# Loading the next head pair's stacks in eight parts between the shift rows, and the residual from ScalarE's queue

## What was changed

The eight DMAs of a whole stack become eight groups of eight DMAs, each of one chunk of 512 columns, placed in SyncE's program in steps 2, 10, 18, ... 58 of the pair. All of them wait for the same event, the last score read of the pair before. The waits of TensorE and of the end count the larger number of DMAs. The reload of x, issued by SyncE as the last pair began, is issued by ScalarE in the first step of that pair. The two loads ahead of the loop (pairs 0 and 1) are as they were.

```diff
+        def load_residual(eng):
+            for c in range(C):
+                eng.dma_start(tiles(x_sb, c), tiles(x_v, c)).then_inc(xres_in, 16)
...
             for s in range(-PROLOGUE, NS + TAIL):
                 if s in shift_at:
                     send_shift(shift_at[s])
-                if 0 < s < NS and step_of[STEPS[s][0]] == s and STEPS[s][0] % C == 0:
-
-                    p = UNITS[STEPS[s][0]][0]
-                    sp.wait_ge(score_read, exp_slot[s - 1] + 2)
-                    if p + 1 < NP:
-                        load_stack(p + 1, stack_in[(p + 1) % 2])
-                    else:
-                        for c in range(C):
-                            sp.dma_start(tiles(x_sb, c), tiles(x_v, c)).then_inc(xres_in, 16)
+                p = UNITS[STEPS[s][0]][0] if 0 <= s < NS else 0
+                if p and p + 1 < NP and (s - step_of[p * C] - 2) % 8 == 0 and s < step_of[p * C] + 8 * C:
+                    at = (s - step_of[p * C]) // 8
+                    sp.wait_ge(score_read, exp_slot[step_of[p * C]])
+                    load_stack(p + 1, stack_in[(p + 1) % 2], at, at + 1)
...
                     exponentials(s, 0)
                     exponentials(s, 1)
+                    if s == step_of[(NP - 1) * C]:
+                        load_residual(act)
...
                 if u % C == 0 and t == 0 and b == 0 and p:
-                    pe.wait_ge(stack_in[p % 2], (p // 2 + 1) * STACK_DMAS * 16)
+                    pe.wait_ge(stack_in[p % 2], (1 + p // 2 * C) * STACK_DMAS * 16)
```

More of the change, by code:

```diff
@@ L425, in _ @@
                 sp.wait_ge(shift_in[b], NU // 2 * 64)
-                sp.wait_ge(stack_in[b], NP // 2 * STACK_DMAS * 16)
+                sp.wait_ge(stack_in[b], (1 + (NP // 2 - 1) * C) * STACK_DMAS * 16)
         @block.gpsimd
```

## What the kernel has to compute

```python
def attention(x):                                   # causal, H = 16 heads
    q, k, v = (proj(W, b) for W, b in ((Wq, bq), (Wk, bk), (Wv, bv)))
    scores = einsum('bhqd,bhkd->bhqk', q, k) * scale
    scores = where(causal, scores, -100000.0)
    return einsum('bhqk,bhkd->bhqd', softmax(scores), v) @ Wo + bo

def ffn(x):
    return relu(x @ W1 + b1) @ W2 + b2

x = x + layernorm(attention(layernorm(x)))
x = x + layernorm(ffn(layernorm(x)))
```

## Where the time went without the edit

| | |
|---|---|
| median of 3 runs | 2100.04 us (2083.95 to 2103.38) |
| profiled execution | 2087.61 us, span 2085.9 us |
| mean granted TensorE clock | 0.935 |
| TensorE busy | 1829.1 us (88%) |
| VectorE busy | 1563.3 us (75%) |
| ScalarE busy | 1352.9 us (65%) |
| GpSimd busy | 311.2 us (15%) |
| chain that ended last, by line | L848 26%, L775 21%, DMA qs<-shift 11%, L795 10% |

### Its profile

The page is one execution under the profiler, slowest core; times in us unless marked ns, Lnnn a source line. Parts: engine busy times, 40 slices in busy tenths (PEclk is TensorE's granted clock), DMA queues, the critical chain, the costliest instruction groups (busy, mean ns, idle before and its releaser), DMA issues.

```text
span 2085.9 us, 41264 instructions
## 1 busy us (share of the span) xinstructions
PE 1829.1 (88%) x16576; PEld 871.2 (42%) x16576; DVE 1563.3 (75%) x1891; ACT 1352.9 (65%) x2702; POOL 311.2 (15%) x631
## 2 busy tenths in 40 slices
PE   6832999979996999899969998999699999979997
PEld 5711333323442333334423333343233333458886
DVE  6541999978785999687859996878599877457764
ACT  3311677868774888587748885877488888734443
POOL 5202100001120000001200000012000000224433
PEclk9955999999997999899979997999799999989999
DMA  6740000100010001000100010002000200000000
GB/s 220 225 110 39 2 1 2 31 32 2 3 39 24 2 2 36 27 2 2 40 23 2 2 37 26 2 2 42 22 2 2 82 2 2 2 1 20 20 20 21
DMA packets 31028, 61.15 MB, mean 29 GB/s; under 512 B 4936, under 2 KB 20680, under 8 KB 29320
## 3 DMA queue, kind: packets, MB, share of 16 engines
q1 hardware_dynamic: 26440, 55.19, 9.1%
q10 hardware_dynamic: 4416, 3.55, 0.6%
HBM read 37.10 MB, written 20.97 MB: 28 GB/s over the span
## 4 chain that ended last, share of the span: by engine, by line
PE 70%; DMA 12%; DVE 7%; ACT 5%; SPq 4%; issue 2%; POOL 0%; DVEq 0%; ACTq 0%
PE ps L848 26%; PE ps L775 21%; DMA qs<-shift 11%; PE ps L795 10%; DVE mx L1050 3%; PE ps L912 3%; PE ps L930 3%; ACT prob L616 3%; PE ps L828 2%; SPq L395 2%; DMA qk_parts<-parts 2%; PE ps L715 1%; PE ps L786 1%; ACT acc_s L622 1%; PE ps L898 1%
## 5 line engine op out<-in xcount | busy, mean ns | idle before, releaser
L1050 DVE TENSOR_REDUCE mx<-ps 128x2 f32<-128x1024 f32 (+3 forms) x1152 | 1287.6, 1135 | 349.4 <-PE ps L795 218.5
L616 ACT ACTIVATE prob<-ps 128x512 f32<-128x512 f32 (+3 forms) x2304 | 1168.5, 561 | 479.3 <-PE ps L775 452.9
L775 PE MATMUL ps<-qs,ks 50*128 50x512 f32 (+3 forms) x2304 | 618.4, 485 | 149.4 <-DMA qs<-shift 134.1
L848 PE MATMUL ps<-prob,vh 128*17 128x256 f32 x8704 | 693.7, 385 | 12.4 <-ACT acc_s L622 12.2
L795 PE MATMUL ps<-ks,qs 48*128 48x512 f32 (+3 forms) x2304 | 502.6, 399 | 37.8 <-DVE parts L1006 30.5
L775 PEld LDWEIGHTS ps<-qs,ks 50*128 50x128 f32 x2304 | 251.1, 187 | 656.7 <-ACT prob L616 456.1
L848 PEld LDWEIGHTS ps<-prob,vh 128*17 128x17 f32 x8704 | 144.9, 95 | 324.2 <-ACT prob L616 163.3
L795 PEld LDWEIGHTS ps<-ks,qs 48*128 48x128 f32 x2304 | 246.5, 193 | 53.1 <-issue 30.9
L504 POOL TENSOR_SCALAR_AFFINE_SELECT prob<-prob 128x256 f32<-128x256 f32 x256 | 104.4, 408 | 559.5 <-ACT prob L616 558.5
L532 POOL TENSOR_TENSOR h_lo<-h_raw,h_hi 128x512 fp32r<-128x512 f32 x64 | 91.8, 1444 | 131.0 <-ACT h_hi L665 129.4
L511 POOL TENSOR_TENSOR attn_sb<-osum,rden 128x128 f32<-128x128 f32 x64 | 25.8, 403 | 479.9 <-DVE rden L1072 479.9
(11 more groups left out here) (97 smaller groups left out, 1097.9 us busy)
## 6 DMA issues: line engine op xcount, KB each, us to landing
qk_parts<-parts SPq DMA_DIRECT2D x32, 512.0 KB, 4.3
qs<-qk_parts SPq DMA_DIRECT2D x14, 512.0 KB
ks<-qk_parts SPq DMA_DIRECT2D x14, 512.0 KB
x<-in_L_attn_x SPq DMA_DIRECT2D x8, 512.0 KB, 5.9
qs<-shift SPq DMA_DIRECT2D x256, 2.0 KB
x_sb<-in_L_attn_x SPq DMA_DIRECT2D x8, 512.0 KB, 7.6
out_dram<-y SPq DMA_DIRECT2D x8, 512.0 KB, 2.9
qs<-qk_parts SPq DMA_DIRECT2D x14, 256.0 KB
```

What stands on the lines that cost most here:

```text
L616: nc.scalar.activation(prob[:, s // 2 % QUADS_IN_RING, h, s % 2, col:CH], bank(EXP_BANK + n % EXP_BANKS)[:, col:CH], ACT.Exp).then_inc(sco ...
L775: mm(bank(EXP_BANK + n % EXP_BANKS)[:, col:CH], ks[p % 2][row:row + AUG, j * P:(j + 1) * P], qs[p % 2][row:row + AUG, c * CH + col:(c + 1) ...
L848: last = mm(bank(ACC_BANK)[group:group + HD + 1, first:end], vh[:, 2 * jq + k, 2 * p + h, :], prob[:, q % QUADS_IN_RING, h, k, first:end], ...
L1050: v.tensor_reduce(mx[:, u % 2, :, t, b], ps[:, at:at + 2, 0:cols], axis=AX.X, op=ALU.max).then_inc(ring_read, 1)
```

## On the chip

Change in run time: -5.0%.

The changed kernel takes 1990.67 us (median of 3 runs, 1983.52 to 1999.38) against 2100.04 us. The ratio is 0.9501, with a 95% interval of 0.9404 to 0.9598. The profiled execution takes 1983.52 us, with a span of 1981.8 us instead of 2085.9 us and a mean granted clock of 0.965 instead of 0.935.

What follows compares the result with a forecast made beforehand. The prediction took TensorE to be held in the attention stage by shifts queued behind whole loads on SyncE's queue. Stalls 89 plus clock 30 minus costs 20 gave about 100 us saved: 1,996 us, range 1,968 to 2,035.

Steps and rivals of the forecast that it cites:

- The stall: Attention stage: TensorE idle behind whole stack loads, 10.2 us per odd and 19.6 us per even pair, 89 us in all.
- The clock: Slow TensorE clock behind each stall: about 7 us after an even pair, 3 us after an odd one, 30 us in all.
- The residues: Attention stage, mainly even pairs: shifts still some us late behind a part of the load, 15 us allowed for all.
- The pacing: Odd pairs: four parts, about 26 us, ahead of the next shift, which went out some 33 us after load begin; no stall.
- ScalarE's eight issues: Last pair: ScalarE issuing the reload of x once, 5 us allowed as a cost.
- The feared other side: Parts in small rows take 20 us, not 6.4; early even-pair and all odd shifts stall: about 2,140 us; slower by over 1%: 0.04.

## Review

### Why the prediction was right

**The main cause** is the order in one queue. The shift rows, a small transfer for which TensorE waits, stood behind a 50 us load of the next pair's stacks in SyncE's queue; the change lets them pass between the pieces of the load. TensorE's waits for them, apart from the very first, fell from 87.0 to 2.0 us, and its matmuls took 27.9 us less, at a clock that no longer fell in these six pairs. Two runs show that the order is enough and that small pieces are not. With the eight large DMAs of the kernel before, only spread between the shifts, the kernel took 1989.49 us, as much as the changed one's 1990.67 us. With the small parts of the change issued in one go it took 2094.62 us, which is 0.9972 of the time before.

**The stall was priced right.** The prediction took TensorE's idle time in the stretches, 10.2 us for an odd and 19.6 us for an even pair and 89 us in all, not the 16.5 and 39 us that the chain gives to the transfer. Measured: the six long waits of the kernel before, 9.8 to 10.2 us in an odd and 18.0 to 18.2 us in an even pair, add up to 84.6 us. The chain's figure would have been 3 x (16.5 + 39.2) = 167 us, more than the whole gain; TensorE had done other work during half of it.

**The clock came out right in its sum, but not in its parts.** The prediction allowed 30 us for matmuls at the lower clock behind a stall: 7 us for an even pair, read from a granted clock of 0.64 in the 20 us that followed one, and 3 us for an odd pair, which was an estimate without a row. Measured: 27.9 us less busy time for the same 16576 matmuls, with the clock at 1.00 in six pairs. But pair 2, an even one, lost only 5.4 us of busy time, and pair 3, an odd one, 6.7 us; the granted clock behind the stall of pair 3 had been 0.69 over 24 us, little better than behind an even pair's. The one term was too high and the other too low, so that the sum agrees is partly luck. The lower clock did not follow the length of the stall in another run either: with all the small parts issued in one go, the waits were 17.5 us shorter than before and the matmuls took 24.0 us longer, some 5 us of them ahead of the first load.

The removed stalls gave back more than their own length: 85.0 us of waiting brought 104.1 us of span. The Trainium skill, in "TensorE: Matmul & The Clock Gate", section "Part 1: The HAM clock gate", has the throttled state as the default, which activity releases. The trace agrees: the granted clock was 0.64 behind a stall and 1.00 where there was none.

**The residues were sized too high.** The prediction set aside 15 us for shifts that would still come late behind a part, mainly in the even pairs, which it took to send shifts every few steps. All waits for a shift but the very first were 2.0 us together, none in these pairs above 0.3 us. In pair 2 of the kernel after, the shifts go out 27.5 to 35.9 us apart, with at most three parts of 6.4 us, by the prediction's own price, between them. Pair 2 takes 188 us and pair 3 189 us, so neither kind has a stall left.

**The pacing was misread in detail.** The prediction counted four parts of 6.4 us ahead of an odd pair's next shift. In pair 1 there were three, issued back to back within 14 us and landed within about 20 us of their first issue, against a shift 33 us after it. The conclusion, no stall there, held with more room than thought.

**The reload of x costs, and no gain from moving it is seen.** The prediction set 5 us against ScalarE's eight issues. They stopped TensorE for 5.93 us once, and the 20 us behind that ran at a granted clock of 0.74. With the reload left on SyncE the wait was gone and the last pair 4.3 us shorter in the profiled executions; there SyncE's next shift was 37 us away and nothing waited for it. In the times of the whole kernel, 1986.82 us against 1990.67 us, the difference is not clear of the scatter.

**The sum.** 89 + 30 - 20 = 99 us were forecast, 109 us were measured in the medians and 104.1 us in the spans. The allowance for late shifts, 15 us against 2.0 us, is the term that was furthest off. The stated time, 1,996 us, lies 104 us below the time before and not 99 us: some 5 us of that stand in no term, and without them the forecast would have been nearly twice as far from the 1990.67 us measured.

**The feared other side did not come.** The way to a slower kernel was that parts in small rows take far longer than their share of the load, 20 us instead of 6.4 us. With all 64 small DMAs in one go, load and shift were through 48.6 us after the first issue, where the whole load had taken about 51 us: rows of 2 KB cost no more than rows of 16 KB here. The 2,140 us that it names for that case follow from no sum that it gives.

**The DMA engines as such were not the main obstacle.** With the undivided load on ScalarE's queue the waits for the shift were 4.9 us beside the first one. Behind the load in the same queue the shift had taken 16.09 to 39.15 us, in a queue beside it 6.75 to 7.88 us in the odd pairs, with nothing ahead of it 1.6 us. The Trainium skill, in "DMA: Bandwidth & Descriptors", section "Queues, rings and completion order", says that each DMA engine takes turns between the queues for which it has work, while descriptors of one ring are taken in order. These three times agree with that. The other queue is still the worse cure, at 2034.32 us: ScalarE has to issue the load, and TensorE stands for some 2 to 3.5 us at it in each of six pairs and then works at a lower clock (0.50 over 12 us in the first of them). Some 10 us of the 44 us by which that kernel is behind the change lie ahead of its first such load, where its granted clock was 0.53 over 45 us against 0.87 in the change; these do not come from the issues.

### What to carry to other kernels

A transfer that an engine waits for must not stand behind a bulk load in the same queue: issue the bulk load in pieces with the urgent transfers between them. Here their order decided, not their size. Price such a stall by the waiting engine's idle time plus the slow clock behind it, not by the length of the transfer in the chain; read that clock behind each kind of stall, as it did not follow the stall's length here. Before moving an issue to a busy engine, look how much time the old queue has before its next urgent transfer.

### What was not expected

- With the load on ScalarE's queue, a stop of TensorE of some 3.5 us was followed by 12 us at a granted clock of 0.50, the lower of its two levels (1.2 GHz), and a further 10 us at 0.75 on average, though TensorE counted as busy throughout. So six short stops cost more in clock than in waiting.
- The clock behind the same stall differs between profiled executions. All kernels begin the attention stage with the same wait of about 47 us. In the 45 us behind it, 195 to 240 us, the granted clock was 0.89 in the kernel before, 0.87 in the change, 0.74 with all small parts in one go and 0.53 with the load on ScalarE's queue, though none of these kernels differs from the others there in what it computes. This is where the last of them lost some 10 us ahead of its first load, and why differences of some 10 us between two single traces should not be given a cause. Whether the kernel or the execution sets it is not shown by one trace of each.
- The undivided load uses few of the DMA engines for most of its time. These two stretches of the kernel before (DMA share and GB/s are the last columns) show all of them busy at first and then about two of sixteen for the rest:

```profile
402.00:406.00 4.00, 3.47 (x30) 1.18 (x27) 3.64 (x4) 3.70 (x8) 0.00 (x0) 1.00 1.14 131
...
414.00:420.00 6.00, 6.00 (x66) 2.25 (x64) 5.64 (x6) 5.31 (x10) 0.00 (x0) 1.00 0.12 49
```

The numbers fit a split by DMAs. Four of the eight DMAs carry 512 KB and read a source of two blocks, the high and the low parts; the other four carry 256 KB and read one block. The first four are 2.1 MB, which at about 50 GB/s is some 42 us, the length of the tail; the others are 1.05 MB, which at 131 GB/s is 8 us, the length of the start. So it may be that a block goes to one engine, and that a load with both blocks taken apart would be much shorter; no run here splits these DMAs to show it.
